# One pattern tile in eight squared on ScalarE instead of VectorE, and eight weight copies written later in the program

### What is the reference?

```python
xn = _layernorm(x)                        # x: 4 x 4096 x 1024
q, k, v = xn@Wq.T+bq, xn@Wk.T+bk, xn@Wv.T+bv      # 16 heads of 64
q, k = rope(rmsnorm(q)), rope(rmsnorm(k))
scores = einsum('bqhd,bkhd->bhqk', q, k)
pattern = square(scores / 64) * causal    # no softmax
s = xn + einsum('bhqk,bkhd->bqhd', pattern, v) @ Wo.T
logits = xn @ gate_w.T + gate_b           # 8 experts, the best 2 kept
g = silu(sum_e softmax(top2(logits))[e] * (xn @ expert_w[e] + expert_b[e]))
out = x + s * g
```

### Which lines change?

Count 1 of the counter joins the counts that ScalarE evicts, so that it has six of eight, and VectorE's cast and square keep count 3 alone. The loop that issues the eight copies of expert weights is written behind attention instead of ahead of the first stage.

```diff
-        for e in range(NE):
-            b.op("gpsimd", lambda E, _e=e: E.dma_start(
-                out=webf_d[_e], in_=we_d[_e]),
-                writes=[f"webf{e}"], dma=True)
...
-                    if e in (0, 2, 4, 5, 7):
+                    if e in (0, 1, 2, 4, 5, 7):
                         b.op("scalar", lambda E, _sp=sp, _pat=pat:
                              E.activation(_pat.ap(0, 2 * QG),
                                           _sp[:, 0:2 * QG], AF.Square),
...
+        for e in range(NE):
+            b.op("gpsimd", lambda E, _e=e: E.dma_start(
+                out=webf_d[_e], in_=we_d[_e]),
+                writes=[f"webf{e}"], dma=True)
+
         zrc = [ABF.alloc(f"zrc{i}", C2 * 128) for i in range(2)]
```

### What does the profiler show before the change?

The page is one execution under the profiler, slowest core; times in us unless marked ns, Lnnn a source line. Parts: engine busy times, 40 slices in busy tenths (PEclk is TensorE's granted clock), DMA queues, the critical chain, the costliest instruction groups (busy, mean ns, idle before and its releaser), DMA issues.

```text
span 2508.8 us, 25656 instructions; the slowest of 8 cores (2486.7 to 2508.8 us)
## 1 busy us (share of the span) xinstructions
PE 1803.4 (72%) x6864; PEld 623.0 (25%) x6864; DVE 1224.4 (49%) x1796; ACT 685.1 (27%) x834; POOL 479.5 (19%) x322
## 2 busy tenths in 40 slices
PE   0004888887993888788878888778548878688785
PEld 0001333333330111121111111122213323233232
DVE  1013565566633666656576666663264343333332
ACT  0002444453441444444444444442000000000000
POOL 0001444553451111111111111110000110300202
PEclk9756888898785555665576555677869899899797
DMA  9995223133315010101011010005402353524432
GB/s 185 113 119 105 76 93 109 40 100 97 107 54 134 9 43 9 47 5 47 17 35 44 9 45 9 18 7 175 172 34 101 134 169 125 177 103 157 144 133 101
DMA packets 145108, 213.13 MB, mean 85 GB/s; under 512 B 57160, under 2 KB 86984, under 8 KB 143440
## 3 DMA queue, kind: packets, MB, share of 16 engines
q1 hardware_dynamic: 139104, 186.29, 23.1%
q0 software_dynamic: 5872, 25.20, 8.0%
HBM read 186.33 MB, written 67.11 MB: 101 GB/s over the span
## 4 chain that ended last, share of the span: by engine, by line
PE 36%; DMA 23%; DVE 17%; issue 9%; ACT 6%; POOL 5%; another core or an unknown queue 3%; SPq 2%; DVEq 0%; ACTq 0%; POOLq 0%
PE p L941 9%; DMA s_abf<-webf 9%; DMA s_af<-x 8%; PE p L760 7%; PE p L706 6%; DVE s_abf L734 6%; PE p L427 5%; ACT s_abf L719 4%; PE p L615 3%; PE p L454 2%; DVE s_abf L724 2%; DVE s_abf L744 2%; POOL s_abf L728 2%; PE p L802 2%
## 5 line engine op out<-in xcount | busy, mean ns | idle before, releaser
L941 PE MATMUL p<-s_abf 128*128 128x512 bf16 x2048 | 500.5, 406 | 131.0 <-DMA s_abf<-webf 83.5
L719 ACT ACTIVATE s_abf<-p 128x1024 bf16<-128x1024 f32 x400 | 408.9, 1023 | 548.6 <-PE p L760 491.8
L760 PE MATMUL p<-s_abf 128*64 128x512 bf16 x1280 | 451.2, 585 | 47.1 <-DVE s_abf L744 35.4
L706 PE MATMUL p<-s_abf 64*128 64x512 bf16 x1280 | 360.8, 553 | 155.2 <-DVE s_abf L724 42.8
L952 DVE SCALAR_TENSOR_TENSOR s_af<-p,s_g_all,s_af 128x512 f32<-128x512 f32 x256 | 189.8, 749 | 280.2 <-PE p L941 279.8
L941 PEld LDWEIGHTS p<-s_abf 128*128 128x128 bf16 x2048 | 205.7, 103 | 416.6 <-issue 217.4
L728 POOL TENSOR_TENSOR s_abf<-s_abf 128x1024 bf16<-128x1024 bf16 x80 | 151.7, 1896 | 779.0 <-DVE s_abf L724 779.0
L744 DVE TENSOR_TENSOR s_abf<-s_abf,s_masks 128x1024 bf16<-128x1024 bf16 x256 | 170.5, 689 | 179.7 <-POOL s_abf L728 102.7
L734 DVE CAST s_abf<-p 128x1024 bf16<-128x1024 f32 x160 | 195.4, 1221 | 86.6 <-PE p L760 85.6
L427 PE MATMUL p<-s_abf 128*128 128x512 bf16 x768 | 198.4, 414 | 12.4 <-DVE s_af L464 9.8
L615 PE MATMUL p<-s_abf 128*128 128x512 bf16 x512 | 148.0, 441 | 66.2 <-DVE s_tiny L536 34.3
(11 more groups left out here) (73 smaller groups left out, 1145.9 us busy)
## 6 DMA issues: line engine op xcount, KB each, us to landing
s_abf<-webf SPq DMA_DIRECT2D x32, 2048.0 KB, 9.1
s_af<-x SPq DMA_DIRECT2D x48, 512.0 KB, 4.7
webf<-we POOLq DMA_DIRECT2D x8, 2048.0 KB, 74.7
vsp<-s_abf SPq DMA_DIRECT2D x32, 256.0 KB, 2.2
xnsp<-s_abf SPq DMA_DIRECT2D x64, 128.0 KB, 1.9
ksp<-s_abf SPq DMA_DIRECT2D x8, 1024.0 KB, 4.7
s_abf<-vsp SPq DMA_DIRECT2D x8, 1024.0 KB, 6.8
s_abf<-ksp SPq DMA_DIRECT2D x8, 1024.0 KB, 5.6
```

Of the source, the lines that this page charges most:

```text
L706: _sp=sp, _ws=wsl: E.matmul(_sp[:, _u * QG:(_u + 1) * QG], kT_w[_ws].ap(_kb * 128, (_kb + 1) * 128, 64 * _u, 64 * _u + 64), qT_sl[_sl].ap( ...
L719: E.activation(_pat.ap(0, 2 * QG), _sp[:, 0:2 * QG], AF.Square),
L760: b.op("tensor", lambda E, _u=u: E.matmul(p01[64 * _u:64 * _u + 64, _u * QG:(_u + 1) * QG], v_w[_ws].ap(_kb * 128 + _u * 64, _kb * 128 + _ ...
L941: _pp=pp, _s=esl: E.matmul(_pp[:, 0:HW], xnT_dh.ap(_ki * SO + _rc * 128, _ki * SO + (_rc + 1) * 128), we_r[_s].ap(_ki * D + _h * HW, _ki * ...
```

### How fast was the old version?

| what | value |
|---|---|
| timed runs, us | 2516.37 and 2571.4, median 2543.89 |
| profiled execution: its own time, us | 2510.36 |
| its span on the slowest core, us | 2508.8 (cores 2486.7 to 2508.8) |
| busy, share of the span | PE 72%, DVE 49%, ACT 27%, POOL 19% |
| granted TensorE clock, mean of the core | 0.747 |

### Did it help?

New time over old: 0.9844, so faster.

The kernel after the change took 2476.98 us (median of 11 runs, 2461.51 to 2508.47), the kernel before, timed beside it, 2517.30 us (median of 10). The ratio is 0.9844 with a 95% interval of 0.9808 to 0.9881: 1.6% faster, clear of noise, and within 2%. The medians are over all runs, the ratio over the fast ones of each kernel, in which neither half of the chip ran slow.

A forecast was written before the change was run, and what follows sets the result against it. Attention was taken to be bound by TensorE's in-order waits for PSUM evictions, with no engine full. Savings of about 20 and 25 us less 10 us on ScalarE left about 35 us: 2516 to 2482 us, range 2450 to 2524.

The forecast's parts named there:

- Moving the copies changes nothing.: Expert-weight copies: depending on nothing, they get readiness 0.0 and are issued ahead of everything that waits, wherever written; no effect.
- Half of TensorE's waits for the casts of counts 1 and 3 go, 20 us.: Attention's score matmuls: of 40.5 us waiting for these VectorE casts, half goes, about 20 us.
- A relieved VectorE takes a third off the waits for its other casts and masks, 25 us.: Attention: VectorE comes sooner to other casts and masks, saving perhaps a third of 42.8 + 34.5 us, 25 us.
- ScalarE costs about 10 us more of waiting.: Attention's score matmuls: 80 new squares add 5 us of waits, more with counts 7, 0, 1, 2 consecutive; 10 us in all.
- The feared queue of four squares in a row: ScalarE in attention: 0.6 us late in each of 80 rounds, nothing won on VectorE, about 2564 us; slower had chance 0.07.
- The sum.: Whole kernel: the savings less ScalarE's added waits leave about 35 us, from 2516 to 2482 us, a gain of 1.4%.
- the mechanism that it began with: Attention: TensorE works in order, and score matmuls wait for one of two PSUM tiles to be evicted; no engine is full.

### Why was the prediction right?

The prediction was 2482 us, about 35 us less, within 2%; it came to 2477 us, and attention fell by 32 us. The main cause of the measured outcome lies in two of the ten rounds of eight tiles that a pair of heads takes, those in which the tile that was moved (count 1, the second of the eight) has to be masked: VectorE, which works in order, no longer has that tile's cast and square in its queue among the masks. With ScalarE evicting only the 16 masked count-1 tiles, attention fell from 931.4 to 914.3 us, 17.2 of the 32 us; with only the 64 unmasked ones it fell by 13.1 us. And the gain has two parts. With the whole change and VectorE loaded with as much other work as had been taken from it, 16.9 us of the gain stayed: that is count 1's eviction itself, which no longer stands in VectorE's queue. The rest is VectorE's shorter queue: the load took 12.0 us from a kernel with VectorE's operations in the same order, and 15.2 us counted from the change as it is, which includes some 3 us for the scheduler's new order.

Point by point:

- *Moving the copies changes nothing.* Right. They depend on nothing and the scheduler still issues them first: over the cores the first starts at 9.1 to 16.9 us after and at 10.9 to 15.3 us before, and a kernel with the copies moved and the evictions as before (one of VectorE's squares cut short) has every engine's operations in the old order. No run moved the copies alone, so that attention begins 5 us sooner is not explained.
- *Half of TensorE's waits for the casts of counts 1 and 3 go, 20 us.* Right: 41.1 us in 95 waits became 17.2 us in 37, 24 us less.
- *A relieved VectorE takes a third off the waits for its other casts and masks, 25 us.* This is the step that was mis-sized, and in the rows it has the wrong sign: the waits for count 6's cast went from 42.8 to 48.9 us, those of the matmuls with v for the masks from 35.4 to 41.4 us. The relief is real, 12 to 15 us by the run with the load put back, but it came out where the prediction had no term: at VectorE's two copies of a finished group and at count 3's cast behind them. TensorE's waits for these copies were 9.1 us before, 2.4 us after and 8.1 us with the load put back, and from count 4's to count 5's score matmul in the first round it took 2.81 instead of 3.70 us, and 3.66 us with the load. The matmuls with v that wait for a mask wait for GpSimd's square of 1.9 us ahead of it, which a lighter VectorE doesn't shorten. With that square cut to 2 columns in the kernel before, which leaves the rest of the tile unsquared, this wait fell from 35.4 to 1.1 us and attention by 26.6 us, in other rounds than those in which the change gained.
- *ScalarE costs about 10 us more of waiting.* Nearly right: 25.3 us became 40.4, 15 us more. The feared queue of four squares in a row did not form: counted from the start of the second score matmul of its step, count 1's eviction starts after 1.2 us on ScalarE, mean of the 8 cores, and count 0's as well. On VectorE it had started after 2.14 us on masked and 1.81 us on unmasked tiles.
- *The sum.* By the rows, 24 us were saved at the casts of counts 1 and 3 and 8 us at the copies of a finished group, and 12 us were lost on the two waits that should have fallen and 15 us on ScalarE. That leaves about 5 us, and indeed TensorE's idle time ahead of these matmuls was 202.3 us before and 199.8 us after. So the mechanism that it began with was right, but that the total came within 3 us of attention's 32 us is luck in part: the rows do not add up to it, and the missing piece is the clock.

The prediction had no word on TensorE's clock. The granted clock is 1.2 or 2.4 GHz, and in attention its mean rose from 0.588 to 0.624. The stretches inside attention on core 0 of the kernel after (window, its length, then busy us and count of each engine, the granted clock, the DMA share and GB/s):

```profile
800.00:1000.00 200.00, 166.49 (x575) 39.70 (x573) 101.02 (x122) 109.47 (x108) 34.07 (x18) 0.59 0.10 27
1000.00:1300.00 300.00, 252.05 (x864) 59.75 (x863) 153.92 (x188) 164.73 (x162) 51.10 (x27) 0.59 0.11 27
1300.00:1640.00 340.00, 269.94 (x996) 67.64 (x996) 178.95 (x219) 188.75 (x186) 58.67 (x31) 0.67 0.09 23
```

The same windows had 0.54, 0.59 and 0.58 in the kernel before, and VectorE was busy for 129.59, 198.57 and 223.40 us in them. Sorted by level, on all cores, the steps wholly at 1.2 GHz took 1.455 us before and 1.414 us after; over 640 steps that is, as an estimate, 26 of the 32 us at the same clock (22 to 29 by how the steps across a change of level are sorted). The rest goes with the larger share of time at 2.4 GHz, where the matmuls themselves are shorter. Cores with a like clock say the same, as an estimate from few of them. Two cores of the kernel before at 0.605 and 0.608 took 926.5 and 928.9 us: 25 us more than the core of the kernel after with the lowest clock (0.615, 902.5 us), and 9 us more than the run with the 64 unmasked tiles alone (0.605, 918.4 us). Three others at 0.591 to 0.596 took 926.1 to 933.1 us, mean 929.6: 15 us more than the run with the 16 masked tiles alone (0.597, 914.3 us) and the run with VectorE loaded (0.593, 914.6 us). So the ranking of the parts stays, but some of what the load took back is the clock, which was 0.624 with the change alone.

This also solves the riddle of the idle rows. As the mean of the cores, and without the one wait of some 35 us for the first keys, idle time ahead of the matmuls fell from 104.5 to 78.4 us in the time at 1.2 GHz and rose from 57.6 to 80.0 us in the time at 2.4 GHz. By the mean clock about 164 us were spent at 2.4 GHz before and 223 us after; 0.35 and 0.36 of that time is idle. Whether the denser work brought the higher clock is only argued: it rose most in rounds 4 and 5, from 0.61 and 0.60 to 0.70 and 0.75, where much waiting had gone, but with GpSimd's square cut short it fell to 0.551 though attention was faster too.

That VectorE's queue is in order is what the first part of the gain needs. In the first round of the kernel before, three masks that had piled up behind a wait of 2.14 us for GpSimd kept count 1's cast waiting for 1.9 us though its scores were there; over all cores count 1's casts on masked tiles started 0.9 us later than ScalarE starts the same eviction after the change. The Trainium skill says it too, "ACT/DVE are strict FIFO" (ScalarE and VectorE), in TensorE: Matmul & The Clock Gate, section "Architectural detail: the array is 16× 32×32, not 1× 128×128"; the trace agrees, with the 0.9 us. In Perfetto Trace Analysis, section "Optimizing Scalar/DVE Operations", the Trainium skill says that handing work to ScalarE may make sense if VectorE is saturated. Here the move paid though VectorE was busy for only 49% of the span; in the two rounds with the masked count-1 tiles it was busy for 82% and 67%, in the other eight for 53% to 72%.

What stays open: what makes up the 13 us of the 64 unmasked tiles wasn't taken apart further, nor were the 3 us between the change with the old and with the new order, which are close to the spread between cores. What raised the clock is open too. Each kernel's attention is known from one profiled execution, so how much it varies from run to run is not.

### What carries over to other kernels?

Look at a balance between engines stage by stage and round by round: an engine that is half idle on average can be the one that TensorE waits for in two rounds of ten, and the tiles to move first are those. In an engine that works in order, ask what stands ahead of an eviction in its queue, and what that waits for; moving the eviction to another queue and taking work off the first are two gains that a run can tell apart by putting the work back. And compare such runs at a like clock where the traces allow it. Where the program is ordered by a scheduler, moving lines of text moves nothing unless a dependence moves with them.

### What did the runs show of the hardware?

- Idle rows of TensorE can stay the same while waiting goes: 202.3 and 199.8 us of idle time for 931.4 and 899.4 us of attention (idle time of the slowest core, attention as the mean of all). At the higher clock the matmuls are shorter (a score matmul of the kernel after took 372 ns at the shortest and 602 ns in the median), and part of what they save comes back as idle time: 0.35 to 0.36 of the time at 2.4 GHz was idle, 0.12 to 0.14 of that at 1.2 GHz, as the mean of the cores.
- Attention may be faster at a lower clock: with GpSimd's square cut short it took 904.9 us at a mean of 0.551, against 931.4 us at 0.588. The granted clock alone ranks no kernels. Between the cores of one kernel it does tell: in the kernel before, attention took 941.8 us on the core at 0.551 and 926.1 us on one at 0.596.
- The same eviction of 128x1024 from PSUM takes ScalarE 1.02 us with the square in it, and VectorE 1.22 us for the cast alone.
